# The wait for the last store moves from the sync engine to TensorE

### What is the reference?

```python
m = (x0 > 0).astype(W.dtype)          # x0: 1024 x 12500
s = m @ W                             # W: 12500 x 16
q = m @ jnp.sum(W * W, axis=-1)
y = 0.5 * (jnp.sum(s * s, axis=-1) - q)   # 1024 values
```

### What does the change do?

The function that is called behind the block is given TensorE in place of the sync engine. The store itself is issued where it was, by the sync engine inside the block. The semaphore and its value are the same.

```diff
-        def end_store(sp):
-            sp.wait_ge(out_stored, 16)
+        def end_store(pe):
+            pe.wait_ge(out_stored, 16)
...
-        end_store(nc.sync)
+        end_store(nc.tensor)
```

### Where does the old version spend its time?

One profiled execution on the slowest core, in us unless ns is written; L12 is line 12 of the kernel. 1 busy time (PEld: TensorE's weight loads), 2 busy tenths in 40 slices (PEclk: granted clock), 3 DMA queues, 4 the chain that ended last, 5 costly groups with the idle time before them and its releaser, 6 DMA issues.

```text
span 126.2 us, 2054 instructions
## 1 busy us (share of the span) xinstructions
PE 39.4 (31%) x812; PEld 35.2 (28%) x812; DVE 49.2 (39%) x60; POOL 8.9 (7%) x18
## 2 busy tenths in 40 slices
PE   0000000150045971000783000684000594447553
PEld 0000000040044861000773000574000483446441
DVE  0005999800646670001680000762000665423553
POOL 0005400000000001000008800000000000000000
PEclk9999999999999998555555555555555559555555
DMA  4999995998977997997797799799779998999990
GB/s 131 425 491 436 395 332 166 332 291 208 332 166 166 280 218 166 197 301 166 166 332 166 166 301 197 166 208 291 166 166 239 218 218 185 218 215 208 208 198 5
DMA packets 2304, 29.78 MB, mean 236 GB/s; under 512 B 512, under 2 KB 896, under 8 KB 1280
## 3 DMA queue, kind: packets, MB, share of 16 engines
q0 software_dynamic: 1872, 22.28, 83.3%
q1 hardware_dynamic: 432, 7.50, 14.3%
HBM read 52.06 MB, written 0.00 MB: 413 GB/s over the span
## 4 chain that ended last, share of the span: by engine, by line
DMA 84%; DVE 5%; PE 5%; POOL 2%; issue 2%; another core or an unknown queue 1%; DVEq 0%
DMA x_plain<-x_dram 47%; DMA x_half<-x_dram 38%; PE acc L266 5%; DVE masks_all L186 3%; POOL x_half L148 1%; DVE mask_last L186 1%; POOL x_plain L154 1%; DVE sums L236 1%; DVE sums L246 0%; DVE halves L259 0%; DVEq L186 0%; DVEq L204 0%; DVEq L223 0%; DVEq L130 0%
## 5 line engine op out<-in xcount | busy, mean ns | idle before, releaser
L266 PE MATMUL acc<-wq_parts,masks_all 128*128 (+2 forms) x791 | 37.9, 219 | 83.3 <-DVE masks_all L186 83.0
L266 PEld LDWEIGHTS acc<-wq_parts,masks_all 128*128 128x128 bf16 (+2 forms) x791 | 34.2, 118 | 86.9 <-issue 86.7
L186 DVE TENSOR_SCALAR masks_all<-x_half 128x2048 bf16 x32 | 21.9, 694 | 44.3 <-DMA x_half<-x_dram 37.1
L186 DVE TENSOR_SCALAR masks_all<-x_plain 128x1792 bf16<-128x1792 bf16 (+4 forms) x11 | 13.3, 1217 | 17.6 <-DMA x_plain<-x_dram 12.9
L148 POOL DMA_DIRECT2D x_half<-x_dram x4 | 2.3, 566 | 62.8 <-DVE masks_all L186 52.3
L171 DVE SCALAR_TENSOR_TENSOR w_sq<-x_plain 128x1584 f32<-128x1584 f32 x1 | 1.8, 1808 | 10.7 <-DMA x_plain<-x_dram 10.7
L154 POOL DMA_DIRECT2D x_plain<-x_dram x5 | 2.7, 556 | 0.0
L160 POOL DMA_DIRECT2D x_last<-x_dram x4 | 2.2, 592 | 0.0
L183 DVE TENSOR_TENSOR wq_parts<-wq_rest,wq_parts 128x1683 bf16<-128x1683 f32 x1 | 1.9, 1917 | 0.0
L179 DVE TENSOR_TENSOR wq_rest<-wq,wq_parts 128x1683 f32<-128x1683 f32 x1 | 1.9, 1911 | 0.0
L266 PE MATMUL acc<-wq_parts,mask_last 128*128 128x51 bf16 x21 | 1.5, 222 | 1.5 <-DVE mask_last L186 1.3
(11 more groups left out here) (5 smaller groups left out, 0.5 us busy)
## 6 DMA issues: line engine op xcount, KB each, us to landing
x_half<-x_dram POOLq DMA_DIRECT2D x4, 4096.0 KB, 31.2
x_plain<-x_dram SPq DMA_DIRECT2D x1, 4096.0 KB, 31.3
x_plain<-x_dram SPq DMA_DIRECT2D x1, 3224.0 KB, 10.0
x_plain<-x_dram POOLq DMA_DIRECT2D x1, 1792.0 KB, 39.1
x_plain<-x_dram POOLq DMA_DIRECT2D x1, 1344.0 KB, 45.0
x_plain<-x_dram POOLq DMA_DIRECT2D x1, 896.0 KB, 48.8
x_plain<-x_dram POOLq DMA_DIRECT2D x1, 448.0 KB, 50.4
x_last<-x_dram POOLq DMA_DIRECT2D x1, 320.0 KB, 52.0
```

The source lines that it names most:

```text
L186: return nc.vector.tensor_scalar(dst, src, 0.0, None, ALU.is_gt)
L266: return nc.tensor.matmul(acc[:, j, 0:PARTS * COLS], mask, weights, start=start, stop=stop, skip_group_check=True)
```

### How long did it take before?

| | us |
|---|---|
| median of three runs | 127.52 |
| the profiled execution | 127.51 |
| its span, first to last instruction | 126.2 |
| VectorE busy | 49.2 |
| TensorE busy (matmul) | 39.4 |

### What was expected?

A chain from VectorE's last write of y through the sync engine's store issue to the wait on its landing was taken to bound the kernel. 127.52 + 0.03 us for the wait instruction gave about 127.55 us, range 127.0 to 128.0.

### Faster or slower?

Run time stayed within half a per cent, up by 0.27%.

The changed kernel took 127.82 us (median of 12 runs, 127.75 to 127.94), the kernel before 127.52 us (12 runs, 127.39 to 127.65): the ratio is 1.0027, with a 95% interval of 1.002 to 1.0035. It is slower by 0.30 us.

A forecast was written before the change was run, and what follows sets the result against it.

The forecast's parts named there:

- nothing moves inside the span: Store issue, its 1.4 us to landing and the barrier stay; the wait still ends at about 126.2 us on TensorE.
- long before: TensorE finished its products long before the barrier ends at 125.4 us, so it can wait as soon as the sync engine.
- the wait instruction itself: At the store's wait behind the block: TensorE's instruction takes 51 ns in place of 17, or +0.03 us.
- the 1.3 us outside the span: Profiled time of 127.51 us less the 126.2 us span; kept unchanged in the sum, with no row showing which engine spends it.
- within 0.2%: Case that the changed kernel's time stays within 0.2% of the kernel before; chance 0.43.
- the way to the slower side: TensorE's slow queue does closing work last, begun 0.8 us later: at most about 128.3 us; slower by over 0.2%: 0.27.
- the way to the faster side: Sync engine's own closing work starts at 125.4, up to 0.8 us earlier: about 126.7 us; faster by over 0.2%: 0.30.

### Why was the prediction right on the path and blind behind it?

**The main cause.** The changed kernel is 0.30 us slower (127.52 to 127.82) because the engine that is released last now is TensorE, and an execution lasts longer behind TensorE's last instruction than behind the sync engine's: time less span averages 1.60 us with TensorE as the last one and 1.32 with the sync engine. That is 0.28 of the 0.30 us. Two runs show that it is TensorE's release: with both engines waiting for the store the kernel still took 127.79 us (1.0028 of the kernel before), and with the sync engine waiting for the store and TensorE given a wait that was fulfilled before it began, it took 127.43, the time of the kernel before (ratio 0.9999).

**Right: nothing moves inside the span.** The prediction held that the store's issue, its 1.4 us to landing and the barrier stay, and that the wait ends at 126.2 on either engine. The trace after shows all of it: the store is issued at 124.72 (124.75 before), the barrier is over by 125.4, the wait on TensorE ends at 126.2, and the span is 126.2 us in both profiled executions. TensorE was free in time, as the prediction had it, though not "long before": in the trace before its last products ended at 124.2 us, 1.2 us ahead of the end of the barrier.

**Right in size, and small: the wait instruction itself.** It was put at 51 ns in place of 17, or +0.03 us. TensorE's wait shows 51 ns after the change, and from the store's issue to the end of the wait the records of the two traces have 1.44 us before and 1.49 after; the wait's own length makes 0.03 of the difference. That is a tenth of the 0.30 us that were measured.

**The step that failed: the 1.3 us outside the span was carried over unchanged.** The sum was the old time plus 0.03 us, 127.55, and so took the remainder to be the same whichever engine waits. It is not. With the wait moved to one engine after the other, time less span averaged 1.32 us (sync engine), 1.46 (VectorE), 1.48 (ScalarE), 1.60 (TensorE) and 1.89 (GpSimd). With 1.60 in place of 1.32 the sum would have been 127.52 + 0.28 + 0.03 = 127.83 us. The sum found 0.03 of the 0.30 us; the range of 127.0 to 128.0 held the time because it left some room, on either side, for closing work of the engines behind the span. Of the three cases "within 0.2%" was called the likeliest (0.43), and the one that came, 0.27% slower, had the smallest chance (0.27).

**Half right: the way to the slower side.** It was that TensorE's slow queue does closing work after its release, now begun 0.8 us later, for a loss of at most 0.8 us. That TensorE's late release costs time is what the runs show, and the loss of 0.30 us stayed within that bound. The slowness of the queue is not the reason: with the wait on GpSimd, where it takes 17 ns as on the sync engine, the remainder was the longest (1.89 us), and with the wait on ScalarE, where it takes 17 ns too, the kernel took 127.65 us against 127.45 of the kernel before in the same set of runs.

**Wrong: the way to the faster side.** It was that the 1.3 us may be the sync engine's own work, which could then hide behind the store, down to 126.7 us. With the wait on any of the other four engines the time was above that of the kernel before, and the sync engine's remainder is the shortest of the five (1.32 us). The step that was wrong is that the remainder would be the sync engine's alone: whichever engine waits in its place brings a longer one. The wait stood on the best engine already.

**The form of the cost.** The runs agree with one rule: the end is the latest, over the engines, of an engine's release plus its own remainder. All five engines waiting at once took 128.12 us, in line with GpSimd's wait alone (127.99; ratios to the kernel before 1.0046 and 1.0043), and not the 128.66 that the added shares would give. Counted from the end of GpSimd's own wait, the remainder was the same in these two profiled executions: 1.886 and 1.889 us. A TensorE that was released at 125.4 cost nothing: 125.4 + 0.05 + 1.60 = 127.05 is earlier than the sync engine's 126.2 + 1.32 = 127.52. Before the change the other four engines were released 0.8 us ahead of the sync engine, more than the 0.57 us by which the longest remainder (1.89) exceeds the shortest (1.32), so their longer remainders were hidden behind the store.

**What stays open.** What an engine does in its remainder is not shown: no row of any trace lies there. The Trainium skill, "Runtime: NRT & Kernel Launch" (The ~15µs preamble/postamble breakdown), lists behind a kernel a barrier that waits for all engines, of about 1.5 us, and a reset of 51 semaphores on each engine, of about 1.5 us. That the engine released last matters agrees with such a barrier. The stated times do not come out here: these two alone make about 3 us, and all that lies outside the span is 1.3 to 1.9 us. For the barrier ahead of a kernel the same section of the Trainium skill states a pass through the five engines in eight hops of 44 ns. No run here shows whether the barrier behind a kernel does the same; eight such hops, 0.35 us, would not be enough alone, since the five remainders spread over 0.57 us, in uneven steps. Whether the engines close each on its own or one behind the other gives the same rule and was not told apart. How much of the 1.3 us lies ahead of the first instruction isn't shown either; only the differences between engines are.

### What carries over to other kernels?

The engine that holds a program's last wait can matter even when the trace shows nothing behind it, so compare the execution's time with its span, and do so for each engine that could hold that wait. Here the order from cheapest to dearest was sync engine, VectorE and ScalarE (not told apart), TensorE, GpSimd, with 0.57 us from first to last; only this one kernel was measured. Keep the final wait on the engine with the shortest remainder and let the others run out early: with the wait left on all five engines, GpSimd among them, the kernel paid GpSimd's full amount.

### What was not expected of the hardware?

- The remainder hardly varies (1.55 to 1.64 us over 12 runs with TensorE last, with a span given to 0.1 us), while the time itself goes with the span. So time less span told VectorE's wait (1.42 to 1.50) from the sync engine's (1.25 to 1.36) without overlap, where the ratio of the times barely did (1.0001 to 1.0019).
- The granted TensorE clock fell at different moments in the two profiled executions, and the span did not notice. Both, in 40 slices of the span (busy tenths of TensorE, tenths of the full clock, 9 standing for 90% or more), the kernel before first:

```profile
PE   0000000150045971000783000684000594447553
...
PEclk9999999999999998555555555555555559555555
```

```profile
PE   0000000050044882000882000684000595447552
...
PEclk9999999999999999999999555555555555555555
```

  In the kernel after the clock was at 2.4 GHz for the first 22 slices and at 1.2 GHz from there, where TensorE went idle behind three busy slices; an earlier idle stretch of three slices left it at 2.4 GHz. In the kernel before it fell at that earlier stretch, after 15 slices and most of the 16th, and came back for one slice near the end. The mean clock was 0.774 against 0.711 and the span 126.2 us in both. In the last slices both were at 1.2 GHz, so these two alone do not show what the clock is worth at the end; but one run with VectorE as the waiter had a mean clock of 1.0, and its span was 126.2 us too. The granted clock is off the path here.
